# A one-core routed block: the sync engine's expert lookups moved ahead of the sorted passes, its transfers put in another order

### Which function is being tuned?

```python
xn = _layernorm(x)
s = attn(xn)                       # spectral filter, code bits, correction
topk_idx, w = _route(xn, ...)      # 8 of 64 experts per token, from 4 of 8 groups
coef = zeros((T, 64)).at[arange(T)[:, None], topk_idx].add(w)
g = einsum('th,ehi->tei', xn, Wg)
u = einsum('th,ehi->tei', xn, Wu)
h = silu(g) * u * coef[:, :, None]
moe_out = einsum('tei,eih->th', h, Wd)
shared = silu(xn @ SWg) * (xn @ SWu) @ SWd
out = x + s * silu(moe_out + shared)
```

### What does the change do?

SP reads twelve sorted pairs into registers once, two after each coefficient load of the first pass, and the double pairs that are written out (up to 6, 4, 2 and 2 in the four segments, where it was 4 in each) use those registers; double pairs behind them, in a loop, still read the list. Within a double pair the order of the transfers goes from

first coefficients, odd gate-up, even down, next even gate-up, second coefficients, odd down

to

odd gate-up, even down, first coefficients, odd down, next even gate-up, second coefficients.

The last even pair of a segment is sent by `close`, which loads the next segment's first pair without a computed index; the row of the last coefficients is computed once per segment (`last_row`). The three coefficient loads for the second pass, which stood together in the last segment, are sent one before the sorted stage, one in segment 1 and one in segment 3.

```diff
+        STATIC = (6, 4, 2, 2)
...
             for a in range(5, n_uses_1 - 2):
                 coefs_of_use(a)
+                for k in range(len(sorted_pairs), min(len(sorted_pairs) + 2, 2 * max(STATIC))):
+                    sorted_pairs.append(experts(PA + k))
...
-            def pair_behind(s, i):
-
-                more = (doubles[s] + (16 - i)) // 18
-                return experts_at(more * (i * 2 + 2) + PA)
...
+            coefs_of_use(n_uses_1)
             sp.wait_ge(zero_rows_out, 16)
             store_coefs(0)
...
-                def double(i, n):
...
-                    use(j, i, n)
-                    odd = experts_at(i * 2 + (PA + 1)) if not isinstance(i, int) else experts(PA + 2 * i + 1)
-                    sp.wait_ge(gu_l_ready, n - N1)
-                    load_gate_up(odd, 1)
-                    if isinstance(i, int) and i == 0 and s + 1 < NS:
-                        store_coefs(s + 1)
-                    sp.wait_ge(wd_l_ready, n - (N1 + 2))
-                    load_down([sp.snap(e, min_val=0, max_val=NE - 1) for e in carried], 0)
-                    more = pair_behind(s, i)
-                    sp.wait_ge(gu_l_ready, n - (N1 - 2))
-                    load_gate_up(more, 0)
-                    use(j + 1, i, n)
-                    sp.wait_ge(wd_l_ready, n - N1)
-                    load_down(odd, 1)
-                    carry(more)
...
-                if s == NS - 1:
-                    for a in range(n_uses_1, n_uses_1 + 3):
-                        coefs_of_use(a)
...
+            def first_coefs_of(s, i, n):
+
+                if i == 0 and s - 1 in SHARING or i == 1 and s in SHARING:
+                    sp.wait_ge(h_ready, n - 2)
+                else:
+                    sp.wait_ge(sgc_ready, n - (2 + not_pool(s if i > 0 else s - 1, 2)))
+                load_s_coefs(s, 2 * i, 0)
+
+            def second_coefs_of(s, i, n):
+
+                sp.wait_ge(sgc_ready, n - not_pool(s if i > 0 else s - 1, 2))
+                load_s_coefs(s, 2 * i + 1, 1)
+
+            def even_weights(chosen, n):
+
+                sp.wait_ge(gu_l_ready, n - (N1 - 2))
+                load_gate_up(chosen, 0)
+
+            def double(s, even, odd, n, coefs):
+
+                sp.wait_ge(gu_l_ready, n - N1)
+                load_gate_up(odd, 1)
+                sp.wait_ge(wd_l_ready, n - (N1 + 2))
+                load_down(even, 0)
+                coefs()
+                sp.wait_ge(wd_l_ready, n - N1)
+                load_down(odd, 1)
...
+            def static_double(s, i):
+                n = unit_of(s, i)
+                double(s, sorted_pairs[2 * i], sorted_pairs[2 * i + 1], n, lambda: first_coefs_of(s, i, n))
...
+            def doubles_from(s, i):
+
+                if i == STATIC[s]:
+                    later_doubles(sp, first[s], doubles[s], lambda n, k: looped_double(s, n, k), i)
+                    return
+                with sp.If(doubles[s] > i):
+                    even_weights(sorted_pairs[2 * i], unit_of(s, i - 1))
+                    second_coefs_of(s, i - 1, unit_of(s, i - 1))
+                    static_double(s, i)
+                    doubles_from(s, i + 1)
+
+            def close(s):
+
+                n = first[s + 1] - 4
+                even_weights(sorted_pairs[0], n)
+                if s in SHARING:
+                    sp.wait_ge(h_ready, n)
+                else:
+                    sp.wait_ge(sgc_ready, n - not_pool(s, 2))
+                load_row_pair(s, last_row[s], 1)
+
+            with sp.If(doubles[0] > 1):
+                static_double(0, 1)
+                doubles_from(0, 2)
+                close(0)
+            for s in range(1, NS):
+                sp.wait_ge(coef_s_out, 32 * (s + 1))
+                static_double(s, 0)
+                if s + 1 < NS:
+                    store_coefs(s + 1)
                 if s == 1:
                     load_rows(3)
+                if s != 2:
+                    coefs_of_use(n_uses_1 + (s + 1) // 2)
+                doubles_from(s, 1)
+                close(s)
```

More of the change, by code:

```diff
@@ L455, in one @@
                 with eng.If(i < doubles):
-                    body(eng.snap(i * 4 + first, min_val=N1 + 4, max_val=N1 + 4 * 80), i)
+                    body(eng.snap(i * 4 + first, min_val=N1 + 4 * done, max_val=N1 + 4 * 80), i)
             with eng.If(doubles > done):
@@ L522, in load_down, with load_row_pair @@
                                  wd[bass.ds(e, 1)].rearrange("a i h -> (a i) h")).then_inc(raw_wd_in[b], 16)
+            def load_row_pair(s, row, b):
+                sp.dma_start(cb_s[b], rank_dram[bass.ds(row, PAIR), s * SEG:(s + 1) * SEG].unsqueeze(0)
+                             .to_broadcast([DI, PAIR, SEG])).then_inc(cb_s_in[b], 16)
             def load_s_coefs(s, j, b):
-                sp.dma_start(cb_s[b], rank_dram[bass.ds(j * PAIR + PA * PAIR, PAIR), s * SEG:(s + 1) * SEG].unsqueeze(0)
-                             .to_broadcast([DI, PAIR, SEG])).then_inc(cb_s_in[b], 16)
+                load_row_pair(s, j * PAIR + PA * PAIR, b)
             def first_done(a):
@@ L553, in _ @@
             load_a_weights(3, chosen[3])
[L554 to L559, removed]
+            sorted_pairs = [experts(PA)]
+            load_gate_up(sorted_pairs[0], 0)
+            sorted_pairs.append(experts(PA + 1))
+            load_gate_up(sorted_pairs[1], 1)
+            load_down(sorted_pairs[0], 0)
+            load_down(sorted_pairs[1], 1)
             coefs_of_use(3)
@@ L566, in _ @@
                 coefs_of_use(a)
+                for k in range(len(sorted_pairs), min(len(sorted_pairs) + 2, 2 * max(STATIC))):
+                    sorted_pairs.append(experts(PA + k))
             sp.wait_ge(depth_ready, 1)
             first, doubles = segments(sp)
+            last_row = [sp.snap(doubles[s] * (2 * PAIR) + (PA - 1) * PAIR, min_val=0, max_val=NE + 32) for s in range(NS)]
             rank_by_tile = rank_dram[0:NE].rearrange("r (s i a p) -> r s i a p", s=NS, a=2, p=P)
@@ L595, in experts_at @@
                         for m in range(PAIR)]
-            def pair_behind(s, i):
-                more = (doubles[s] + (16 - i)) // 18
-                return experts_at(more * (i * 2 + 2) + PA)
[L602 to L610, removed]
+            third = experts_at((doubles[0] + 16) // 18 * 2 + PA)
             sp.wait_ge(gu_l_ready, 2)
@@ L628, in _ @@
             load_row_coefs(3)
[L630 to L644, removed]
-                def double(i, n):
-                    j = 2 * i if isinstance(i, int) else 0
-                    if isinstance(i, int) and i == 0:
-                        sp.wait_ge(coef_s_out, 32 * (s + 1))
-                    use(j, i, n)
-                    odd = experts_at(i * 2 + (PA + 1)) if not isinstance(i, int) else experts(PA + 2 * i + 1)
-                    sp.wait_ge(gu_l_ready, n - N1)
-                    load_gate_up(odd, 1)
-                    if isinstance(i, int) and i == 0 and s + 1 < NS:
-                        store_coefs(s + 1)
-                    sp.wait_ge(wd_l_ready, n - (N1 + 2))
-                    load_down([sp.snap(e, min_val=0, max_val=NE - 1) for e in carried], 0)
-                    more = pair_behind(s, i)
-                    sp.wait_ge(gu_l_ready, n - (N1 - 2))
-                    load_gate_up(more, 0)
-                    use(j + 1, i, n)
-                    sp.wait_ge(wd_l_ready, n - N1)
-                    load_down(odd, 1)
-                    carry(more)
-                if s > 0:
-                    double(0, n0)
@@ new lines, in double, with unit_of @@
+            def double(s, even, odd, n, coefs):
[6 more added lines that the diff above has]
+                load_down(odd, 1)
+            def unit_of(s, i):
+                return sp.snap(first[s] + 4 * i, min_val=N1 + 4, max_val=N1 + 4 * 80) if i else first[s]
+            def static_double(s, i):
+                n = unit_of(s, i)
+                double(s, sorted_pairs[2 * i], sorted_pairs[2 * i + 1], n, lambda: first_coefs_of(s, i, n))
@@ new lines, in looped_double, with coefs @@
+            def looped_double(s, n, i):
+                even_weights(experts_at(i * 2 + PA), n - 4)
+                sp.wait_ge(sgc_ready, n - (4 + not_pool(s, 2)))
+                load_s_coefs(s, i * 2 - 1, 1)
+                def coefs():
+                    sp.wait_ge(sgc_ready, n - (2 + not_pool(s, 2)))
+                    load_s_coefs(s, i * 2, 0)
+                double(s, experts_at(i * 2 + PA), experts_at(i * 2 + (PA + 1)), n, coefs)
+            def doubles_from(s, i):
[7 more added lines that the diff above has]
+                    doubles_from(s, i + 1)
@@ L682, in segment @@
-                nested(1)
-            for s in range(NS):
-                segment(s)
+                if s != 2:
+                    coefs_of_use(n_uses_1 + (s + 1) // 2)
+                doubles_from(s, 1)
+                close(s)
             end = first[NS]
             sp.wait_ge(gu_l_ready, end - N1)
```

(2 more changed lines are left out.)

### What did one profiled run look like?

One profiled execution on the slowest core, in us unless ns is written; L12 is line 12 of the kernel. 1 busy time (PEld: TensorE's weight loads), 2 busy tenths in 40 slices (PEclk: granted clock), 3 DMA queues, 4 the chain that ended last, 5 costly groups with the idle time before them and its releaser, 6 DMA issues.

```text
span 353.0 us, 5853 instructions
## 1 busy us (share of the span) xinstructions
PE 287.3 (81%) x1253; PEld 226.3 (64%) x1253; DVE 272.1 (77%) x690; ACT 185.7 (53%) x371; POOL 183.8 (52%) x184
## 2 busy tenths in 40 slices
PE   0496845956978999999999998798999594999972
PEld 0396844635756888888877676575676373888651
DVE  5999999994499988986777667657767574797793
ACT  1658353652433565656786564556566352646531
POOL 2155528510046777734456454524664877766743
PEclk9999555996978999999999999989999987899998
DMA  7400000032154597469853444446354393357424
GB/s 235 138 0 0 3 1 0 1 60 56 27 150 115 173 260 223 141 173 214 244 172 123 163 146 159 153 123 196 115 182 129 125 259 94 113 164 213 146 78 161
DMA packets 40345, 46.12 MB, mean 131 GB/s; under 512 B 12016, under 2 KB 30448, under 8 KB 40304
## 3 DMA queue, kind: packets, MB, share of 16 engines
q1 hardware_dynamic: 37744, 40.39, 39.5%
q0 software_dynamic: 2560, 5.31, 4.8%
HBM read 36.14 MB, written 9.54 MB: 129 GB/s over the span
## 4 chain that ended last, share of the span: by engine, by line
PE 33%; DVE 28%; SPq 15%; issue 10%; DMA 7%; POOL 4%; ACT 1%; POOLq 1%; DVEq 0%; ACTq 0%
PE gu_ps L723 7%; PE gu_ps L724 6%; PE gu_ps L725 6%; SPq L521 4%; DMA sfc<-coef_by_rank_sorted 4%; SPq L516 3%; POOL sgc_all L1830 3%; PE y_ps L724 3%; PE y_ps L723 3%; PE y_ps L725 3%; SPq L594 2%; SPq L525 2%; DVE work L1501 2%; DMA raw_gu<-in_wgu 2%; DVE hl_all L1546 1%
## 5 line engine op out<-in xcount | busy, mean ns | idle before, releaser
L1538 DVE TENSOR_TENSOR y_ps<-y_ps,sgc_all 128x512 f32<-128x512 f32 x84 | 58.6, 698 | 37.9 <-POOL sgc_all L1830 32.6
L1830 POOL TENSOR_TENSOR sgc_all<-sg_all,sfc 128x512 f32<-128x512 f32 x40 | 51.8, 1301 | 48.0 <-ACT sg_all L1227 28.0
L1227 ACT ACTIVATE sg_all<-gu_ps 128x512 f32<-128x512 f32 x92 | 54.9, 597 | 41.0 <-PE gu_ps L725 34.5
L1233 ACT ACTIVATE hh_all<-y_ps 128x512 fp32r<-128x512 f32 x92 | 55.0, 598 | 31.2 <-DVE y_ps L1538 30.2
L1546 DVE TENSOR_TENSOR hl_all<-y_ps,hh_all 128x512 fp32r<-128x512 f32 x92 | 62.6, 681 | 0.3 <-ACT hh_all L1233 0.3
L1849 POOL DMA_INDIRECT rows_sorted<-xc,pos x32 | 32.9, 1029 | 9.6 <-issue 9.6
L1864 POOL DMA_INDIRECT moe_rows<-xc,ids x32 | 31.6, 986 | 9.8 <-issue 9.2
L723 PE MATMUL gu_ps<-xs_h,gu_l 128*128 128x512 f32 x44 | 18.9, 430 | 12.4 <-ACT sg_all L1227 8.4
L1830 POOL TENSOR_TENSOR sgc_all<-sg_all,cb_a 128x512 f32<-128x512 f32 x14 | 18.6, 1330 | 18.2 <-ACT sg_all L1227 17.3
L1823 POOL TENSOR_TENSOR wa_l<-raw_a,wa_h 128x384 fp32r<-128x384 f32 x5 | 5.8, 1174 | 33.6 <-ACT wa_h L1209 33.6
L723 PE MATMUL gu_ps<-xh,wa_l 128*128 128x512 f32 x40 | 17.2, 430 | 7.3 <-ACT sg_all L1227 5.0
(11 more groups left out here) (287 smaller groups left out, 805.5 us busy)
## 6 DMA issues: line engine op xcount, KB each, us to landing
sfc<-coef_by_rank_sorted SPq DMA_DIRECT2D x22, 512.0 KB, 4.1
cb_a<-coef_by_expert SPq DMA_DIRECT2D x40, 256.0 KB, 4.2
raw_gu<-in_wgu SPq DMA_DIRECT2D x48, 64.0 KB, 1.8
xc<-rows_sorted SPq DMA_DIRECT2D x4, 528.0 KB, 5.9
x_sb<-in_x SPq DMA_DIRECT2D x8, 256.0 KB, 5.0
xc<-moe_rows SPq DMA_DIRECT2D x8, 256.0 KB, 5.8
out_y<-sfc SPq DMA_DIRECT2D x8, 256.0 KB, 2.0
raw_wd<-in_wd SPq DMA_DIRECT2D x44, 32.0 KB, 2.8
```

What stands on the lines that cost most here:

```text
L1227: act.activation(sg[b], g_bank, ACT.Silu).then_inc(silu_ready, 1)
L1233: act.activation(hh[q], u_bank(q), ACT.Copy).then_inc(hh_ready, 1)
L1538: dve.tensor_tensor(u_bank(q), u_bank(q), by, ALU.mult).then_inc(h_ready, 1)
L1830: pool.tensor_tensor(sgc[b], sg[b], cb[:, b * BLK:(b + 1) * BLK], ALU.mult).then_inc(sgc_ready, 1)
```

### What were the times without the change?

| what | value |
|---|---|
| median of 3 runs (lowest to highest) | 356.27 us (354.61 to 361.81) |
| profiled execution: its time, its span | 354.88 us, 353.0 us |
| PE busy | 287.3 us, 81% |
| DVE busy | 272.1 us, 77% |
| ACT, POOL busy | 185.7 us (53%), 183.8 us (52%) |
| POOL multiplication by sorted coefficients (L1830) | 40 times, 1301 ns each |

### Did it help?

Change in run time: +1.5%.

The changed kernel takes 362.4 us (median of four, 360.85 to 362.55) against 356.01 us for the kernel before: a ratio of 1.0146, interval 1.0099 to 1.0193. The changed kernel is slower by 1.5 to 1.8%, where 346.5 us, or 2.7% faster, was forecast. The profiled execution took 362.55 us, its span is 360.7 us.

The account below looks back on a forecast made before the run. The prediction took SP's queue and the round trips behind it as the sorted stage's bound. Ten double pairs at about 10.5 instead of 11.5 us save 10 us, scatters and segment starts taking the rest: likeliest 346.5 us, range 339 to 354.

Parts of the forecast that it names:

- ten double pairs at 1 us each: Sorted stage: a double pair was put at about 10.5 us instead of 11.5, ten of them saving 10 us.
- aside on TensorE's clock: PE in the sorted stage: the gain could pass 17.3 us a little if clock dips in slices 26, 31, 32 go.
- the ceiling of PE's idle time: Sorted stage: PE stands idle 13.4 and 3.9 us, 17.3 us in all, taken as the most to win back.
- The send of even gate-up weights at 200.37 us: SP's queue: read as the next even gate-up in the first segment's third double pair, start of a seven-double-pair span to 280.70 us.
- the 11.5 us taken for a double pair: Sorted stage before the change: time per double pair, from even gate-up sends at 200.37 and 280.70 us, seven double pairs apart.
- the lookups, 1.27 and 1.58 us: SP's path in each double pair: register reads at 195.26 to 196.53 and 198.79 to 200.37 us, 2.85 us removed.
- the outside case: Second coefficients behind odd down and next even gate-up: if late, 1 us more per double pair, about 366 us; slower 0.07.
- second loop: Coefficient buffers: two POOL multiplications (2.1, 1.3 us), send 0.6, landing 4.1, in all 8.1 us against PE's 8.6.
- 28.5 us of SP's time: SP's queue: lookups of 2.85 us in each of ten double pairs go; not all was expected to come back.
- the second pass's coefficient loads as leaving the last segment's path: SP's sends: six more coefficient sends leave the last segment's path or are spread; no separate size given.

### Why was the prediction wrong?

**The main cause.** The new order sends a double pair's odd down weights, behind a wait for the split of the previous ones, ahead of its second coefficients. The coefficients are what POOL, and through DVE the matmuls, wait for. Moving only the odd down behind the second coefficients again, with all else of the change kept, brought 362.4 us to 349.28 us (ratio to the kernel before 0.981 instead of 1.015): 13.1 us from this one place.

**What was right.** The lookups were on the path, and the price of taking them out was about right: ten double pairs at 1 us each, 10 us, were forecast; the held registers won 9.3 us in the old order (356.8 to 347.5 us) and 9.5 us in the new one (371.9 to 362.4 us). With registers in the old order the kernel took 347.5 us, close to the 346.5 us that were forecast for the whole change. The forecast's aside on TensorE's clock was right as well: the ceiling of PE's idle time could move a little "if the clock dips … go with the gaps". From the first matmul of the stage's second double pair to the end of its last, the same 439 matmuls kept PE busy for 106.9 us in the kernel before, 108.1 us in the changed one and 101.1 us with registers in the old order, at a mean granted clock of 0.95, 0.93 and 1.00. Some readings were off without changing the outcome. Of the 17.3 us of idle PE time, 5.0 us lie behind the sorted stage, in the second pass. The send of even gate-up weights at 200.37 us belongs to the fourth double pair, not the third, and the 11.5 us taken for a double pair is an average over three segment starts; in segment 0 one took 9.2 to 10.0 us. The clock dips are in slices 26 and 32 to 34 of the page, counted from 0.

**The step that failed.** The forecast took the lookups, 1.27 and 1.58 us, out of SP's path and added nothing for what the new order puts there. It named the right place, "the second coefficients now stand behind odd down and next even gate-up with their waits", and put it at 1 us for each double pair, 366 us; but it kept this as the outside case, at a chance of 0.07, and its sum held only what was removed. The term that was put at nothing measured 14.9 us for the whole order (362.4 against 347.5 us), 13.1 us of it for the odd down alone, against the 9.3 to 9.5 us that the registers won. In the kernel before, the second coefficients went out 2.3 us after their buffer was free: 1.58 us of lookups and the even gate-up were what stood between. In the changed kernel they go out 2.9 us after: the odd down's wait and two sends, from 199.91 to 201.58 us, took the lookups' place, then a gap and the even gate-up as before. With the odd down behind them, and no lookups, it is 0.15 us. Placing the order of the sends beside the time at which each buffer comes free, from the trace before, would have shown that 1.6 us left this path and as much came back. The forecast's second loop, from a freed coefficient buffer to the next use, held 8.1 us "before any queueing in SP"; measured, one turn was 9.96 us: 2.5 us for two multiplications, 2.9 us until SP's send and 4.4 us to land.

**Queue time and path time were taken for one thing.** The forecast counted 28.5 us of SP's time as freed. The lookups went, but SP then stood 37.1 us waiting at the down weights, with the more urgent coefficients behind. The Trainium skill, DMA: Bandwidth & Descriptors, in its section Anatomy of one DMA — SWDGE (gpsimd) path, says that the DMA engines do not wait on semaphores, and that a wait happens on the issuing sequencer before dispatch. That section is about GpSimd's transfers, and these are SP's, but the trace agrees: the 37.1 us stand in SP's queue at the line of the down weights, and the coefficient broadcasts sent behind them land in a median of 4.4 us.

**The spread loads were taken for a gain, and were a loss.** The forecast booked the second pass's coefficient loads as leaving the last segment's path. Put ahead of sorted coefficients, together with the last segment's row load, they made the second coefficients of segment 1, the second of four, take 7.5 us from send to use, and PE, idle for 5.4 us there, ran its next matmuls at about half its clock (granted 0.52). Putting them back, with all else of the change kept, took the kernel from 362.4 to 359.6 us. That is a net figure: by the traces, with the loads back the sorted stage was 8.0 us ahead until the last segment and lost 3.6 us of it there, where the loads then stood together (that they caused this is not shown).

**What stays open.** The exits of the nested branches show issue pieces of up to 1.22 us at the end of the first segment. Leaving out the loop code there gave 360.8 us, with an interval that overlaps the changed kernel's, so neither their cause nor their price is settled. Where the second pass's loads would stand best is open too.

### What carries over to other kernels?

In one queue with waits, as SP's here, order the transfers by how soon the engines need them and how long they take to land, not by the order in which their buffers come free: a wait for a buffer that is needed late holds everything behind it (13.1 us here). When work is taken out of a queue, look at what now stands ahead of the critical send, and count that in the sum beside what was removed. A change with two parts is best measured by its four corners: here the held registers were worth 9.3 to 9.5 us faster and the new order 15 us slower.

### What did the hardware show beside this?

Saved lookups were worth as much in the new order, where SP waited 37.1 us at another place (9.5 us), as in the old one, where the kernel before waited 4.2 us for coefficient buffers (9.3 us): a long wait in a queue does not by itself mean that its other work is free. A broadcast of 512 KB, which lands 4.4 us after its issue in the median, took 7.5 us to its use with about 1 MB of other loads sent just ahead of it. And a register-held pair costs little: 24 expert numbers were held through the stage, with a double pair taking 8.8 us in the old order, where its matmuls alone need 8.6 us (four units of nine matmuls of 0.24 us).
